# A selective-scan block: the x path in partition order 4c + j, its two intermediate rows stored as one transfer each

**Profile.** One profiled execution on the slowest core, in us unless ns is written; L12 is line 12 of the kernel. 1 busy time (PEld: TensorE's weight loads), 2 busy tenths in 40 slices (PEclk: granted clock), 3 DMA queues, 4 the chain that ended last, 5 costly groups with the idle time before them and its releaser, 6 DMA issues.

```text
span 3570.3 us, 63707 instructions
## 1 busy us (share of the span) xinstructions
PE 3005.8 (84%) x19444; PEld 1928.0 (54%) x19444; DVE 3355.6 (94%) x2589; ACT 2918.7 (82%) x6446; POOL 3303.5 (93%) x1667
## 2 busy tenths in 40 slices
PE   7688888888888888888888888888888888888877
PEld 4345555555555555555555555555555555555544
DVE  0699999999999999999999999999999999999998
ACT  4788888888888888888888888888888888878765
POOL 0699999999999999999999999999999999999997
PEclk8789999989999999999899999999999999999988
DMA  8655556555556555555555655555655555655532
GB/s 248 171 159 174 175 164 178 173 165 170 178 165 176 171 168 171 177 164 175 172 168 171 178 162 176 172 166 172 179 159 177 175 162 174 182 157 167 152 123 71
DMA packets 277564, 601.38 MB, mean 168 GB/s; under 512 B 27025, under 2 KB 93841, under 8 KB 277234
## 3 DMA queue, kind: packets, MB, share of 16 engines
q1 hardware_dynamic: 277234, 597.27, 56.1%
HBM read 477.89 MB, written 119.28 MB: 167 GB/s over the span
## 4 chain that ended last, share of the span: by engine, by line
POOL 42%; issue 37%; DVE 12%; ACT 4%; PE 2%; DMA 1%; SPq 1%; POOLq 1%; DVEq 0%; ACTq 0%
POOL h L1181 27%; POOL dbu L1190 7%; DVE h L1049 4%; POOL dtx L1206 4%; POOL dbu_third L1199 4%; DVE ps_dbu L1039 2%; DVE h L1082 2%; DVE h L1070 2%; ACT dec L843 1%; POOLq L250 1%; DMA xsh<-xs_rows 1%; DVE h L1067 1%; ACT L924 0%; DVE yz L1095 0%; DMA xs_rows<-xs 0%
## 5 line engine op out<-in xcount | busy, mean ns | idle before, releaser
L1181 POOL TENSOR_TENSOR h<-h,c_bc 128x1024 f32<-128x1024 f32 x1022 | 2400.9, 2359 | 131.2 <-DVE h L1049 116.7
L843 ACT ACTIVATE dec<-rep,a_neg 128x256 f32<-128x256 f32 x2816 | 1193.9, 495 | 222.4 <-DVE h L1049 218.3
L1049 DVE TENSOR_TENSOR_SCAN h<-dec,ps_dbu 128x1024 f32<-128x1024 f32 x512 | 1169.5, 2284 | 41.6
L558 PE MATMUL ps_sum<-h,fold 128*32 128x256 f32 x8192 | 693.1, 412 | 497.1 <-POOL h L1181 492.2
L1039 DVE TENSOR_TENSOR ps_dbu<-rep,ps_b 128x1024 f32<-128x1024 f32 (+1 forms) x768 | 875.4, 1140 | 34.9 <-DMA rep<-dtx_rows 4.3
L872 ACT ACTIVATE ps_dbu<-rep,a_neg 128x256 f32<-128x256 f32 x1024 | 447.0, 468 | 270.5 <-DVE h L1070 238.2
L538 PE MATMUL ps_zo<-xz,w_in 128*128 128x256 f32 x2048 | 647.3, 471 | 0.7 <-issue 0.7
L558 PEld LDWEIGHTS ps_sum<-h,fold 128*32 128x32 f32 x8192 | 164.9, 110 | 887.4 <-POOL h L1181 764.2
L1190 POOL TENSOR_TENSOR dbu<-rep,b_bc 128x1024 f32<-128x1024 f32 x256 | 604.5, 2361 | 3.5 <-DMA b_bc<-bc_rows 3.5
L1082 DVE TENSOR_TENSOR_SCAN h<-ps_dbu,dbu 128x512 f32<-128x512 f32 x512 | 593.3, 1200 | 0.9 <-ACT ps_dbu L872 0.9
L538 PEld LDWEIGHTS ps_zo<-xz,w_in 128*128 128x128 f32 x2048 | 459.6, 236 | 188.2 <-issue 115.1
(11 more groups left out here) (130 smaller groups left out, 2639.0 us busy)
## 6 DMA issues: line engine op xcount, KB each, us to landing
rep<-dtx_rows SPq DMA_DIRECT2D x512, 512.0 KB, 4.6
dtx_rows<-dtx SPq DMA_DIRECT2D x512, 128.0 KB
xs_rows<-xs SPq DMA_DIRECT2D x128, 262.0 KB, 2.3
xsh<-xs_rows SPq DMA_DIRECT2D x128, 262.0 KB, 3.5
xsh<-xs_rows SPq DMA_DIRECT2D x128, 261.5 KB, 4.3
xsh<-xs_rows SPq DMA_DIRECT2D x128, 261.0 KB, 5.1
xsh<-xs_rows SPq DMA_DIRECT2D x128, 260.5 KB, 5.8
x_ln<-x SPq DMA_DIRECT2D x32, 512.0 KB, 6.1
```

The costliest lines, as they stand in the source:

```text
L558: last = nc.tensor.matmul(ps_y[j * CB:(j + 1) * CB, a * T:(a + 1) * T], fold[:, :], h[:, i % NH, j, :], start=False, stop=(n == QN - 1))
L843: last = nc.scalar.activation(dec[:, n, j, :], rep[:, k, 0, j, :], ACT.Exp, scale=a_neg[:, 2 * m + k, j, n:n + 1])
L1049: v.tensor_tensor_scan(h[:, n, :, :].rearrange("p c t -> p (c t)"), dec[:, n, :, :].rearrange("p c t -> p (c t)"), ps_dbu[:, :], 0.0, ALU. ...
L1181: nc.gpsimd.tensor_tensor(hb, hb, c_bc[:, par, n, :][:, None, :].to_broadcast([P, NB, T]), ALU.mult).then_inc(s_hc, 1)
```

**Timings so far.**

- median of three: 3571.34 us (3571.26 to 3573.47)
- the profiled execution, its own time: 3572.14 us
- its span, first to last instruction: 3570.3 us
- VectorE (DVE) busy: 3355.6 us, 94%
- GpSimd (POOL) busy: 3303.5 us, 93%
- TensorE (PE) busy: 3005.8 us, 84%
- ScalarE (ACT) busy: 2918.7 us, 82%
- the 16 DMA engines: 56.1%
- granted TensorE clock, mean: 0.922
- broadcasts rep<-dtx_rows: 512 of 512.0 KB, 4.6 us to landing
- stores dtx_rows<-dtx: 512 of 128.0 KB, no landing time given

**Computes.**

```python
ada = einsum('bc,ec->be', silu(c), ada_w) + ada_b
shift, scale, gate = split(ada, 3, axis=1)
xn = layernorm(x, ln_g, ln_b) * (1.0 + scale[:, None, :]) + shift[:, None, :]
x_in, z = split(einsum('bsd,ed->bse', xn, in_proj_w), 2, axis=-1)
u = silu(causal_depthwise_conv(x_in, conv_w) + conv_b)
dt_r, Bm, Cm = split(einsum('bsd,ed->bse', u, x_proj_w), [64, 80], axis=-1)
dt = softplus(einsum('bsr,dr->bsd', dt_r, dt_proj_w) + dt_proj_b)
A = -exp(A_log)
# for each t:
h = h * exp(dt_t[:, :, None] * A) + (dt_t * u_t)[:, :, None] * B_t[:, None, :]
y_t = einsum('bdn,bn->bd', h, C_t)
# then
y = (y + u * D_param) * silu(z)
return x + gate[:, None, :] * einsum('bsd,ed->bse', y, out_proj_w)
```

**Patch.** The channels of the x path are put on partitions in another order: partition 4c + j of a block of 128 now holds channel 32j + c, where channel 32j + c was on partition 32j + c. The host permutes the rows and columns of the weights accordingly. A store of dtx, formerly two transfers with four outer rows (j) of 32 x 256 numbers, becomes one transfer whose outer dimension is the 128 partitions; dtx_rows has the same contents. z, the sum over states and the output keep their order, so the product with D takes a permuted diagonal, made from eye_order, a new input of 128 x 128 that is loaded into dbu with the small constants.

```diff
@@ -33,7 +33,7 @@
 
 
 def mamba_block(nc, x, c_t, ln_g, ln_b, ada_wt, ada_b_col, in_wt, conv_w, conv_b, xproj_wt, dt_wt,
-                dt_b, a_log, d_param, out_wt, eye, eye_blocks, eye_taps, b_pick, out):
+                dt_b, a_log, d_param, out_wt, eye, eye_order, eye_blocks, eye_taps, b_pick, out):
     F32 = mybir.dt.float32
     ACT = mybir.ActivationFunctionType
     ALU = mybir.AluOpType
...
@@ -326,9 +326,8 @@
             def store_dtx(g, par, m, w):
 
                 need(eng, (s_dtz, s_xdt)[w], NP * g + m + 1)
-                for a in (0, 1):
-                    eng.dma_start(dtx_dram[m, w, a].rearrange("i j t -> j i t"),
-                                  dtx[:, w, a * T:(a + 1) * T]).then_inc(s_dts, 16)
+                eng.dma_start(dtx_dram[m, w].rearrange("a i j t -> (i j) a t"),
+                              dtx[:, w, :].rearrange("p (a t) -> p a t", a=2)).then_inc(s_dts, 16)
 
             def spread(g, par, m, k, w):
 
...
@@ -337,7 +336,7 @@
                     eng.wait_ge(s_mod, 2)
                     eng.wait_ge(s_gate, 1)
                 if w == 0:
-                    need(eng, s_dts, 64 * (NP * g + m + 1))
+                    need(eng, s_dts, 32 * (NP * g + m + 1))
                     need(eng, s_dec_last, 2 * s - 2)
                 else:
                     need(eng, s_dbu_last, s - 1)
...
@@ -364,7 +363,7 @@
 
             eng.dma_start(cond, c_t.rearrange("k p b -> p k b")).then_inc(s_cond, 16)
             small = [(ident[:, :], eye), (a_neg[:, :, :], a_log), (cw[:, :, :], conv_w), (eye4[:, :], eye_taps), (cb[:, :], conv_b),
-                     (dpar[:, :], d_param), (lng[:, :], ln_g), (lnb[:, :], ln_b), (adb[:, :], ada_b_col)]
+                     (dpar[:, :], d_param), (dbu[:, 0, 0:P], eye_order), (lng[:, :], ln_g), (lnb[:, :], ln_b), (adb[:, :], ada_b_col)]
             assert len(small) == SMALL
             for k in range(KC):
                 eng.dma_start(ada_w[k], ada_wt[k]).then_inc(s_ada[k], 16)
...
@@ -890,7 +889,7 @@
             mean_of(0)
             rstd_of(0)
             for e in range(NC):
-                last = nc.scalar.activation(diag_d[:, e, :], ident[:, :], ACT.Copy, scale=dpar[:, e:e + 1])
+                last = nc.scalar.activation(diag_d[:, e, :], dbu[:, 0, 0:P], ACT.Copy, scale=dpar[:, e:e + 1])
             last.then_inc(s_taps, 1)
             def ada_row(part):
                 nc.scalar.activation(ada_rows[:, part * D:(part + 1) * D], ps_ada[part][0:B, 0:D],
...
@@ -1023,7 +1022,7 @@
 
             def make_dt(g, par, m):
                 M = NP * g + m
-                need(dve, s_dts, 64 * M)
+                need(dve, s_dts, 32 * M)
                 need(dve, s_l, M + 1)
                 v.scalar_tensor_tensor(out=dtx[:, 0, :], in0=ps_dt, scalar=0.0, in1=sp[:, :],
                                        op0=ALU.max, op1=ALU.add).then_inc(s_dt, 1)
...
@@ -1245,7 +1244,7 @@
             over_groups(pool, step)
 
 
-SMALL = 9
+SMALL = 10
 
 
 def columns(vector, parts):
...
@@ -1267,6 +1266,10 @@
          L0_cond_out_proj_w)]
     D, DI = x.shape[2], in_w.shape[0] // 2
     kd, nch, kc = D // P, DI // P, cond.shape[1] // P
+    mixed = (np.arange(DI) // P * P).reshape(nch, CB, -1) + (
+        np.arange(P).reshape(-1, CB).T)[None]
+    mixed = mixed.reshape(-1)
+    order = mixed[0:P]
     arrays = {
         "x": x,
         "c_t": cond.T.reshape(kc, P, cond.shape[0]),
...
@@ -1274,16 +1277,17 @@
         "ln_b": columns(ln_b, kd),
         "ada_wt": ada_w.T.reshape(kc, P, 3 * D),
         "ada_b_col": columns(ada_b, 3 * kd),
-        "in_wt": in_w.T,
-        "conv_w": conv_w.reshape(nch, Q, CB, -1).transpose(3, 2, 0, 1).reshape(P, nch, Q),
-        "conv_b": columns(conv_b, nch),
-        "xproj_wt": x_w.T.reshape(nch, P, -1),
-        "dt_wt": dt_w.T,
-        "dt_b": dt_b.reshape(1, DI),
+        "in_wt": np.concatenate([in_w[0:DI][mixed], in_w[DI:]]).T,
+        "conv_w": conv_w[mixed].reshape(nch, Q, CB, -1).transpose(3, 2, 0, 1).reshape(P, nch, Q),
+        "conv_b": columns(conv_b[mixed], nch),
+        "xproj_wt": x_w.T[mixed].reshape(nch, P, -1),
+        "dt_wt": dt_w[mixed].T,
+        "dt_b": dt_b[mixed].reshape(1, DI),
         "a_log": a_log.reshape(nch, P // CB, CB, Q, -1).transpose(2, 3, 0, 1, 4).reshape(P, nch, P // CB, -1),
-        "d_param": columns(d_param, nch),
+        "d_param": columns(d_param[mixed], nch),
         "out_wt": out_w.T,
         "eye": np.eye(P, dtype=np.float32),
+        "eye_order": np.eye(P, dtype=np.float32)[order],
         "eye_blocks": np.repeat(np.eye(CB, dtype=np.float32), Q, axis=0),
         "eye_taps": np.tile(np.eye(CB, dtype=np.float32), (P // CB, 1)),
         "b_pick": np.repeat(np.concatenate([np.eye(16, dtype=np.float32), np.zeros((16, 16), np.float32)]
```

**Predicted.** The prediction took VectorE to bound the kernel, busy 3355.6 of 3570.3 us. Its terms summed as 3571.3 - 3.0 (first scan) + 0.7 (new load) = 3569.0 us, with a range of 3565.5 to 3571.9 us.

**Outcome.** New time over old: 0.9979, so close to no change.

| | before | after |
|---|---|---|
| median of 12 runs | 3571.7 us (3569.61 to 3573.47) | 3564.26 us (3561.89 to 3566.44) |
| ratio | | 0.9979, 95% interval 0.9971 to 0.9986 |
| the profiled execution, its own time | 3572.14 us | 3564.27 us |
| its span | 3570.3 us | 3562.4 us |
| VectorE busy | 3355.6 us | 3354.7 us |

What follows compares the result with a forecast made beforehand.

Steps and rivals of the forecast that it cites:

- The steady state gains nothing: In the repeated steps: shorter stores only lengthen slack, so each of the 128 steps keeps its 26.8 us.
- The first store of the fill holds back the broadcast behind it: In the fill: the broadcast leaves near 91 us instead of 95.44, making the first scan's decays ready 3.0 us earlier.
- The reason that was read from a landing: In the fill: the store of xs, 128 rows wide and twice as large, lands in 2.3 us; dtx stores would match that pace.
- The stores lie on the path once: While the pipeline fills: the stores delay VectorE only there, through its 4.29 us wait for the broadcast; 3.0 us gained.
- The new 64 KB load costs 0.7 us: In the opening queue: neighbouring loads take 0.44 to 1.6 us to issue, so the added load was charged 0.7 us.
- The sum: Whole kernel: 3571.3 us less 3.0 us at the first scan plus 0.7 us for the new load gives 3569.0 us.

**Why the prediction was wrong.**

The main cause of the measured outcome: the stores of dt and dt times u now go over all DMA engines instead of a quarter of them, and this shortens the fill (what runs before the first step) and the first step, which happen once. In the steady state it changes nothing that the traces show. The kernel went from 3571.7 to 3564.26 us. With the stores alone put back to four outer rows it took 3571.91 us; with the wide stores alone on the old kernel, 3565.85 us; with the stores of the first two steps wide (128 outer rows) and the 126 others narrow (four), 3565.33 us.

Times within the kernel are counted below from the first make_dt, the VectorE instruction that writes dt once a step. In the profiled executions the stretch from the first of them to the third, which holds the fill's last part and the first step, took 52.84 us in the kernel before and 50.10 us with the stores alone put back, and 43.73 to 44.33 us in the four kernels whose first two steps' stores are wide.

- **The steady state gains nothing: right.** The prediction argued that the stores of a step are issued 12 us before the next broadcast needs them. The period is 26.81 us before and 26.80 us after, and with narrow stores in the loop alone 112 steps took 3003.2 us against 3003.3 us with wide ones.

- **The first store of the fill holds back the broadcast behind it, with 3.0 us to gain at the first scan: right in mechanism and size for what it counted.** Before, the broadcast left 8.0 us after the stores began to be issued, after the change 3.2 us, and the first scan came 15.00 us instead of 18.08 us after the first make_dt: 3.1 us. The reason that was read from a landing (a store of 128 rows and twice the bytes landed in 2.3 us) holds too: where the store ran nearly alone, it moved 87 to 93 GB/s at 0.27 to 0.28 of the DMA engines before, and 356 GB/s at 1.01 after. The Trainium skill, in "DMA: Bandwidth & Descriptors", section "Why a DMA increments its semaphore by 16 and not by 1", says that the number of engines a transfer uses is the largest up to 16 that divides the outermost dimension of both its sides. By that rule four outer rows give 4 engines and 128 give 16, and the shares of this trace agree (0.27 x 16 = 4.3, 1.01 x 16 = 16.2).

- **The stores lie on the path once, with VectorE's wait up to the first scan as all there is to gain: this is the step that failed, and a main term was missing from the sum.** The prediction stopped at the first scan, and the fill stores the pieces of two steps. Two things go on behind it. The broadcast that leaves earlier stands in SyncE's queue ahead of the convolution's store and loads, so these move too: 4.7 us earlier, counted from the first make_dt (99.26 - 87.22 = 12.0 us against 102.12 - 85.35 = 16.8 us). And the second piece's narrow stores are under way while that store and those loads are. The convolution ends in a wait of VectorE in its first step, 10.37 us before and 4.91 us after. That is 5.5 us, against 3.1 us for the term that was counted. With the first piece alone narrow and all others wide the kernel took 3568.79 us, with the second alone narrow 3567.33 us, and with none narrow 3563.27 us: 5.5 and 4.1 us more. Not all of that is the stores': up to the third make_dt the profiled executions show 3.9 and 0.9 us more, and another 1.4 and 1.5 us lie behind the last make_dt, where TensorE's granted clock was lower for a while (0.56 to 0.59 against 0.76 to 0.81) and for which no cause was tested. The row of 8.55 us (the issuing of the second piece's stores) and the wait of 10.37 us were both in the trace of the kernel before.

- **The new 64 KB load costs 0.7 us: about right in the traces, though the times cannot show it.** The prediction took the neighbours' issues as 0.44 to 1.6 us; one of them took 4.60 us. From the issue of the load just ahead of the new one to the first make_dt it was 74.83 and 74.94 us in the two kernels without the new load and 75.69 to 76.18 us in the six with it, 0.8 to 1.3 us more. The kernel with the load, the new order and the old stores took 3571.91 us against 3572.12 us before, and the interval, 0.999 to 1.0008, would hide that. The start of the kernel after lagged 1.87 us in all; the other 1.1 us came ahead of the new load, and that issue alone differs by 1.4 us between executions (10.09 to 11.52 us).

- **The sum.** Counted were 3.0 - 0.7 = 2.3 us; measured were 7.4 us. The two profiled executions, 7.9 us apart, have 3.1 us at the first scan and 5.5 us at the wait in the first step, less 1.87 us of a later start, which makes 6.7 us at the third make_dt; another 0.6 us came over the next 109 steps, within the spread of 2921.41 to 2922.02 us that all eight profiled executions have there, and the last 0.6 us behind them. What the wait gives back differs between executions: with all stores narrow it was 10.37 us in one and 7.68 us in the other, against 4.24 to 4.92 us in four kernels with these stores wide, so 5.5 us is the size of one pair, and 7.68 against 4.80 us, or 2.9 us, is that of another. Of the 5.5 us, 0.9 us is TensorE's clock: before, TensorE had been idle for 5.74 us ahead of the convolution, its granted clock was 0.50, and the convolution took 1.94 us; after, at 1.00, it took 1.07 us.

- **How the second piece costs time.** Issuing its stores took 8.55 us before and 0.91 us after, but that is not what the convolution waited for: with the issuing done at 111.14 us, SyncE still waited 2.9 us for the convolution's store to land before it issued the loads, as it did with the stores alone put back (2.9 us) and with the second piece alone narrow (4.0 us). That leaves the DMA engines which its stores share with the convolution's store and loads, by exclusion and not by a run of its own. From the issue of that store to the convolution it was 23.2 us before, 20.95 us with the stores put back and 20.6 us with the second piece alone narrow, against 20.3 us after and 20.2 us with four wide stores. How large this part is therefore stays open, between 0.3 and 3 us in these traces. The number of issues in itself costs nothing that can be seen: four wide ones gave 3563.27 us.

**What to carry to other kernels.**

Look at the outermost dimension of both sides of every transfer: a rearranged pattern can leave it at 4, and the DMA share of a stretch in which the transfer runs nearly alone shows it (0.27 here, against 1.01 with 128 rows). A transfer that hides in the steady state can still stand in the path of the fill; there, follow not only the first thing that waits for it but each later item of the same queue, up to the first step's last wait. And do not stop the sum where the bottleneck engine starts: list its waits of the whole first period, as they all are paid once and all may shrink.

**What the runs showed of the hardware.**

A store of 1 KB rows ran at 87 to 93 GB/s with four outer rows and at 356 GB/s with 128, and its last issue landed after 6.08 and 1.97 us. Four issues of such narrow stores, put behind other transfers, took SyncE 5.02 to 8.55 us; two or four wide ones took 0.91 and 1.99 us at the same place. Width alone does not set this: one step later, behind other transfers, two wide ones took 5.06 us and four wide ones 5.48 us, and in the steady stretch shown two wide ones took 3.00 us and four narrow ones 3.61 us. TensorE's granted clock went from 1.00 to 0.50 while it was idle for 5.74 us, and the next sixteen matmuls took 1.94 us instead of 1.07 us. The start of a kernel, up to its first make_dt, took 85.3 to 87.2 us in the eight executions profiled; 1.4 us of that spread was there when the load just ahead of the new one (dpar) was issued, and 0.8 to 1.3 us went with the extra load behind it.
